# Chosen experts and last graph layer of a small graph network: norms in two passes, node mean by products, one bias row, merged weights, counts scaled ahead

## The chip, the cores and the metric

The kernel runs on one core of a Trainium2 chip. The metric is the device time of one launch in microseconds (us), median of the runs. The core has five engines that work side by side and meet at semaphores: TensorE (PE: matrix products and transposes; PEld is its weight load), VectorE (DVE), ScalarE (ACT), GpSimd (POOL) and SyncE (SP, which only issues DMAs here). SBUF is the on-chip memory, PSUM the memory that TensorE writes to; all data of the parts below is 32-bit.

## The reference, cut to what matters

x has 625 nodes of 256 numbers. Eight blocks follow, each `x = x + block(layernorm(x))`: for L0 to L3 a graph layer and an expert layer. The change touches the end of the L2 graph layer, the L2 expert layer and the L3 graph layer.

```
# L2 graph layer (attention over edges), its end: y is 625x256
y = out + bias + xn                      # xn = layernorm(x)
x = x + ((y - mean(y)) / sqrt(var(y) + eps) * ln_w + ln_b)

# L2 expert layer: one choice of two experts for all nodes
xn = layernorm(x)
logits = mean_over_nodes(xn) @ Wr + br   # 8 numbers
rw = softmax(logits); scale = cap / load where load > cap; rw = softmax(rw * scale)
top_w, top_i = top_k(rw, 2); top_w = softmax(top_w)
out = sum_j top_w[j] * (gelu(xn @ W1[top_i[j]] + b1) @ W2[top_i[j]] + b2[top_i[j]])
x = x + layer_norm(out + xn, gamma, beta)

# L3 graph layer: a batch norm over the nodes, two products, then the graph convolution
xn = layernorm(x)
h = xn @ w1.T + b1
h = relu((h - mean_over_nodes(h)) * rsqrt(var_over_nodes(h) + eps) * gamma + beta)
xw = (h @ w2.T + b2) @ w_gcn.T
deg = edges into each node + 1;  dinv = rsqrt(deg)
out[n] = sum over edges m->n and m = n of xw[m] * dinv[m] * dinv[n]  + b_gcn
x = x + out
```

## The kernel before, in words

Nodes lie in T = 5 tiles of R = 125 partitions; X, Z, VS and CT are `[125, 5, ...]`. X is the residual, Z the normalised input. XT, QT and KT hold activations turned, two chunks (KC = 2) of 128 features by 625 nodes. CT holds the edge counts between nodes (source on the partition, destination along the row). H[0] and H[1] are PSUM banks 0 to 3, Y[0] and Y[1] banks 4 and 5, G0 and G1 banks 6 and 7.

There is no planner. Each engine has its own straight program, in the order written, and waits for semaphores: what stands behind a waiting instruction on its engine waits too. The helpers are these.

- `normalise` (lines 1216 to 1230, VectorE): statistics of each tile (L1219), their aggregate (L1222), variance plus eps (L1224, which raises ln_var), a wait for GpSimd's power -1/2 (L499, `ln_power`), and five tiles of subtract and scale (L1229), the last of which raises ln_out.
- `keep_warm(bank, n)` (L609): n products of the 128x128 unit matrix that nobody reads.
- `turn` (L594): a number of keep_warm, the wait for ln_out, and ten transposes of Z. ScalarE's `turned_in` (L1016) copies them to XT.
- `wide` (L601): products of 128 features by all 625 nodes, in slices of 512 and 113.

The order around the change, before:

1. L2 graph layer. 40 units of attention (5 tiles of 8 heads) run round TensorE, ScalarE, VectorE and GpSimd. After each tile VectorE divides the mix by its sum (L1299), adds the bias row (L1703), adds to Z (L1705) and takes statistics of Z (L1707).
2. `normal_add("l2o")`. Aggregate and variance, X plus the shift row over all tiles (L1715) while GpSimd takes the power, the five tiles of L1229, Z times the scale row (L1719), X plus Z (L1721). Then `normalise("l2f")` with five statistics of its own.
3. TensorE has 64 keep_warm (the warm argument of `turn`), then ten transposes, 5 keep_warm, ten small products with Wr (L754), and after VectorE's copy LG (L1729) five products with mean_of, a 125x125 matrix of 1/625 (L944). VectorE adds br2 (L1732) and goes through two softmaxes and a top-2 (L1736 to L1766). `picked` releases SyncE's loads of both experts' weights (L448 to L450). TensorE does 30 keep_warm meanwhile.
4. `experts(s)`, twice: four `wide` products, ScalarE's Gelu on each (L1178, after in_sel has both bias loads), and 20 products to Y (L772), which VectorE adds, weighted, into Z (`combine`, L1452). After both come five transposes of the dense weights (L951), five products with b2 (L956), five additions (L1783).
5. TensorE counts the degrees: 25 products of a 125x125 block of CT with one column of ones (L961), then 30 keep_warm. VectorE runs `normal_add("l2p")` with five statistics, deg (L1789) and `normalise("l3g")`, also with its own statistics.
6. L3 graph layer. `wide` with w1; ScalarE copies to QT with the bias (L1183); VectorE takes the statistics of QT (L1795, L1796) and the affine constants (`affine`, up to L1363); GpSimd raises both to -1/2; ScalarE's ReLU fills KT (L1186); `wide` with w2; ScalarE copies to QT (L1190); ten products with w_gcn (L982), scaled by dinv to VS (L1801); 25 products of CT blocks with VS (L990, five to a tile). VectorE adds the self loop, scales and adds b_gcn, and adds to X (L1806, L1808, L1810). Then `normalise("l3f")` with five statistics; TensorE has 24 keep_warm in its `turn`.

The last `sparse_experts("l3")` follows.

Of the kernel before, what the change touches and what calls it, by code (L numbers as in the profile page):

```python
# [77 lines left out]
class Steps:  # L78
# [9 lines left out]
    def wait(self):  # L88
        self.eng.wait_ge(self.sem, self.base + self.n)
# [10 lines left out]
def graph_network(nc, a, out):  # L100
    with ExitStack() as ctx:
# [77 lines left out]
        FBI = sb("FBI", [P, KC])  # L179
        LG = sb("LG", [R, T, EXPERTS])  # L180
# [168 lines left out]
        in_sel = sem("in_sel")  # L349
# [14 lines left out]
        LN = {k: i for i, k in enumerate(["l0g", "l0f", "l1g", "l1f", "l1n", "l2g", "l2o", "l2f", "l2p", "l3g", "l3f"])}  # L364
        TURN = {k: i for i, k in enumerate(["l0_0", "l0_1", "l0_2", "l0f", "l1g", "l1f", "l2g", "l2f", "l3g", "l3f"])}
# [37 lines left out]
        def _(sp):  # L403
# [54 lines left out]
        def _(pool):  # L458
# [122 lines left out]
            power(dinv[:, :], deg[:, :], R, bn_affine, LAYERS, bn_rstd)  # L581
# [5 lines left out]
        def _(pe):  # L587
# [303 lines left out]
            turn(Z, TURN["l0f"], ln_out, LN["l0f"] + 1, 30)  # L891
# [45 lines left out]
            turn(Z, TURN["l2g"], ln_out, LN["l2g"] + 1, 40)  # L937
# [11 lines left out]
            pe.wait_ge(routed, 3)  # L949
            for t in range(T):  # L950
                last = pe.transpose(G5[0:EXPERTS, t, 0:R], WD[:, t, :], ident[0:R, 0:R])  # L951
            last.then_inc(wt_ready, 1)
            pe.wait_ge(wt_done, 3)
            for t in range(T):
                pe.wait_ge(y_free, 2 * T + t + 1)
                pe.matmul(Y[t % 2][0:R, 0:D], WT[:, t, :], b2[:, 2, :], start=True, stop=True).then_inc(y_ready, 1)  # L956


            for t in range(T):
                for k in range(T):  # L960
                    last = pe.matmul(G0[0:R, t:t + 1], CT[:, k, t * R:(t + 1) * R], ones[:, 0:1],  # L961
                                     start=(k == 0), stop=(k == T - 1))
# [930 lines left out]
```

## Time and profile before

| what | us |
|---|---|
| median of 3 runs (lowest, highest) | 1266.85 (1265.69, 1270.77) |
| the profiled execution's own time | 1267.87 |
| its span, first to last instruction | 1265.6 |
| TensorE busy (share of the span) | 1130.0 (89%) |
| VectorE busy | 571.4 (45%) |
| ScalarE busy | 416.4 (33%) |
| GpSimd busy | 199.3 (16%) |
| mean granted TensorE clock | 0.916 |

The profile is of one execution. Times in rows count from the span's start. PEclk is the granted TensorE clock as a share of full speed: 1.00 is 2.4 GHz and 0.50 is 1.2 GHz; a figure between them is a stretch that holds both. The record count of a group of matmuls is twice the number of products in the code, and once the number of transposes; a few records can be missing. A row ends in square brackets with the idle time before it and the instruction that ended it.

### The profile page before, as it was taken

How to read it: one execution, taken by the hardware profiler on the slowest of the kernel's cores; microseconds unless marked ns; L12 is line 12 of the kernel's file. 1: busy time of each engine (PE TensorE's matmuls, PEld its weight loads, DVE VectorE, ACT ScalarE, POOL GpSimd, SP SyncE). 2: the span in 40 equal slices, each digit the busy share in tenths (PEclk: the TensorE clock that was granted, in tenths of full speed). 3: DMA queues.
4: the chain of work that ended last, by engine and by line, in shares of the span. 5: the costliest groups of instructions: out<-in, count | busy, mean ns of one | idle time of the engine just before them, and what ended most of it. 6: DMA issues, size and time to landing. Idle time of an engine off the chain costs nothing.

```text
span 1265.6 us, 21624 instructions
## 1 busy us (share of the span) xinstructions
PE 1130.0 (89%) x7848; PEld 973.7 (77%) x7848; DVE 571.4 (45%) x1764; ACT 416.4 (33%) x981; POOL 199.3 (16%) x182
## 2 busy tenths in 40 slices
PE   9999898989989999786899997976689978999995
PEld 9898575766779999665789996665588757888884
DVE  8998562534652002468620004167762425522223
ACT  1001572634533443068134441356611010122220
POOL 2000400000021002244030004155510000300003
PEclk9999999989989999879889999666678889899998
DMA  6000000000038997000099991000001000767772
GB/s 181 1 1 1 33 2 29 5 0 10 1 123 294 326 325 242 25 17 1 7 323 315 323 325 43 1 1 1 1 1 68 17 1 1 244 226 271 251 271 88
DMA packets 40984, 139.07 MB, mean 110 GB/s; under 512 B 9465, under 2 KB 24057, under 8 KB 29907
## 3 DMA queue, kind: packets, MB, share of 16 engines
q1 hardware_dynamic: 31744, 124.28, 28.2%
q0 software_dynamic: 9168, 13.83, 3.8%
q8 instruction: 45, 0.74, 0.2%
q14 instruction: 27, 0.22, 0.1%
HBM read 125.42 MB, written 12.61 MB: 109 GB/s over the span
## 4 chain that ended last, share of the span: by engine, by line
PE 73%; DVE 13%; POOL 3%; ACT 3%; DMA 3%; issue 3%; POOLq 0%; SPq 0%; DVEq 0%; ACTq 0%
PE PS L862 16%; PE PS L883 12%; PE PS L660 7%; PE PS L609 7%; PE PS L624 6%; PE PS L601 6%; PE PS L674 5%; PE PS L650 3%; POOL VS L519 3%; PE PS L725 2%; DVE WA L1322 2%; DMA slot_results<-row_space 1%; PE PS L772 1%; PE PS L906 1%; PE PS L810 1%
## 5 line engine op out<-in xcount | busy, mean ns | idle before, releaser
L862 PE MATMUL PS<-XB,WA 128*128 128x128 f32 (+1 forms) x1904 | 236.1, 283 | 3.3 <-ACT XB L1106 1.0
L862 PEld LDWEIGHTS PS<-XB,WA 128*128 128x128 f32 (+1 forms) x1904 | 227.1, 189 | 14.8 <-issue 7.2
L883 PE MATMUL PS<-WB,HT 128*128 128x256 f32 x748 | 173.5, 382 | 0.0
L609 PE MATMUL PS<-ident 128*128 128x128 f32 x1112 | 151.5, 303 | 5.3 <-POOL ident L464 2.2
L883 PEld LDWEIGHTS PS<-WB,HT 128*128 128x128 f32 x748 | 136.7, 190 | 21.6 <-issue 5.8
L609 PEld LDWEIGHTS PS<-ident 128*128 128x128 f32 x1112 | 147.8, 218 | 6.9 <-issue 2.2
L660 PE MATMUL PS<-ident,WB 125*125 125x125 f32 x600 | 111.6, 325 | 39.7 <-DVE WA L1322 26.7
L660 PEld LDWEIGHTS PS<-ident,WB 125*125 125x125 f32 x600 | 88.9, 220 | 59.9 <-issue 56.9
L1124 ACT ACTIVATE HT<-PS,WA 128x128 f32<-128x128 f32 x272 | 85.0, 364 | 141.4 <-PE PS L862 141.3
L1616 DVE COPY row_space<-PS 128x256 f32<-128x256 f32 x45 | 19.1, 425 | 238.2 <-PE PS L883 237.0
L1034 ACT ACTIVATE WB<-WB,nmx 125x625 f32<-125x625 f32 x120 | 97.5, 812 | 78.5 <-DVE nmx L1316 46.6
L624 PE MATMUL PS<-HT 125*125 125x313 f16 x800 | 109.5, 298 | 3.3 <-DVE HT L1248 2.8
L624 PEld LDWEIGHTS PS<-HT 125*125 125x125 f16 x800 | 106.8, 137 | 5.9 <-DVE HT L1248 3.4
L537 POOL TENSOR_TENSOR KT<-LNC,HT 125x625 f32<-125x625 f32 x60 | 83.8, 1399 | 100.9 <-DVE mx L1313 43.1
L519 POOL DMA_INDIRECT VS<-slot_results,POSL x30 | 36.9, 1229 | 376.2 <-DMA slot_results<-row_space 367.9
L674 PE MATMUL PS<-WA,VS 125*64 125x125 f32 (+1 forms) x1200 | 77.4, 327 | 4.0 <-ACT WA L1043 3.1
L674 PEld LDWEIGHTS PS<-WA,VS 125*64 125x64 f32 (+1 forms) x1200 | 62.3, 151 | 12.4 <-ACT WA L1043 4.0
L1043 ACT ACTIVATE WA<-PS 125x625 f32<-125x625 f32 x80 | 55.2, 690 | 44.2 <-PE PS L660 44.2
L1313 DVE CUSTOM_DVE_ANT_0 WB<-PS,LNC 125x625 f32<-125x625 f32 x60 | 48.6, 809 | 43.7 <-PE PS L650 40.4
L1119 ACT ACTIVATE SG<-PS 128x128 f32<-128x128 f32 x102 | 28.2, 277 | 115.7 <-PE PS L862 115.7
L1247 DVE TENSOR_SCALAR HT<-iota_n,row_space 125x626 f16<-125x626 f16 x160 | 61.7, 386 | 0.8 <-PE PS L624 0.5
L1593 DVE TENSOR_TENSOR HT<-PS,SG 128x128 f32<-128x128 f32 x102 | 29.6, 291 | 70.2 <-ACT SG L1119 70.2
(289 smaller groups left out, 1267.7 us busy)
## 6 DMA issues: line engine op xcount, KB each, us to landing
WB<-in_l_w SPq DMA_DIRECT2D x34, 1024.0 KB
WA<-in_l_w SPq DMA_DIRECT2D x17, 1364.0 KB, 6.3
WA<-in_l_w SPq DMA_DIRECT2D x17, 1030.0 KB, 5.7
WA<-in_l_w SPq DMA_DIRECT2D x17, 1028.0 KB, 5.7
WB<-in_l_w SPq DMA_DIRECT2D x17, 640.0 KB
slot_results<-row_space SPq DMA_DIRECT2D x45, 128.0 KB, 5.6
row_space<-slot_rows SPq DMA_DIRECT2D x42, 128.0 KB, 2.2
slot_rows<-KT SPq DMA_DIRECT2D x1, 2176.0 KB, 21.9
```

The costliest lines, as they stand in the source:

```text
L519: pool.indirect_dma_start(VS[:, t, k * D:(k + 1) * D], None, YS, bass.IndirectOffsetOnAxis(ap=POSL[:, t, k:k + 1], axis=0))\
L537: nc.gpsimd.tensor_tensor(SC[k % 2], lnc[:, t, 0:N], HT[0:R, (4 if name == "l1" else 0) + h, :], ALU.add).then_inc(source_terms, 1)
L601: last = pe.matmul(slot[0:rows_out, lo:lo + w], lhs[c], rhs[c][:, lo:lo + w], start=(c == 0), stop=(c == len(lhs) - 1))
L609: pe.matmul(bank, ident[:, :], ident[:, :], start=True, stop=True)
L624: last = pe.matmul(PS[0:R, bank, 0:HALF], OHD[:, n % RING, t * R:(t + 1) * R], OHS[:, n % RING, 0:HALF], start=(b == 0), stop=(b == GROUP ...
L660: last = pe.transpose(G5[0:R, s, 0:R], PR[:, k % 2, s * R:(s + 1) * R], ident[0:R, 0:R])
L674: last = pe.matmul(YT[t % 2][j * dh:(j + 1) * dh, c, :], VS[:, s, h * dh:(h + 1) * dh], turned_probs(g * per + j, per)[:, s, :], start=(s ...
L862: last = pe.matmul(HB[j % 2][0:w, k * SLOTS:(k + 1) * SLOTS], WA[s][:, f * n1 + at:f * n1 + at + w], XB[:, s, f, :], start=(f == 0), stop= ...
L883: last = pe.matmul(YB[:, 0:D], HT[0:w, m, 0:SLOTS], WB[s][0:w, m * D:(m + 1) * D], start=(m == 0), stop=(m == len(hid) - 1))
L1034: act.activation(PR[:, k % 2, :], SM[:, k % 2, :], ACT.Exp, bias=nmx[:, k % 2:k % 2 + 1], accum_out=den[:, t, h:h + 1]).then_inc(prob, 1)
L1124: last = act.activation(HT[:, m, 0:SLOTS], HB[j % 2][:, k * SLOTS:(k + 1) * SLOTS], ACT.Gelu, bias=WA[s][:, 2048 + m:2049 + m])
L1247: v.tensor_scalar(OHD[:, n % RING, :], iota_n[0:R, 0:N + 1], dst_f[:, n:n + 1], None, ALU.is_equal)
```

## The change

- `Steps.wait(but)` can leave the newest steps out. `normalise` can raise a semaphore after each tile. OUTS numbers ln_out, since the two `normal_add` no longer use it.
- `normal_add` is written anew, per tile: Z = (Z - mean) * scale while the power is taken, then X = Z * rstd + X, each tile's statistics behind it. The shifts (ln_b, beta, b_gcn) are added to X, and bias2 to Z, by GpSimd ahead of time (`shift_residual`).
- The mean over nodes comes from products of Z with mean_of between the transposes, and one pair of products with Wr.
- b2 of the chosen experts: one transpose and one product inside the first expert, added to Z before `combine`. `combine` takes the statistics of Z in its second round.
- w2 and w_gcn of L3 are multiplied before `turn("l2f")` (transposes of w2, ScalarE copies, four products), the b2 row likewise; the l3_w load goes ahead of `ln_power("l2o")` on GpSimd's queue. The degree products move there too.
- GpSimd adds the self loops to CT and multiplies its rows by dinv during the L2 experts.
- L3: VectorE's statistics read PSUM, ScalarE's ReLU reads PSUM; one product instead of two; each tile ends in one instruction and its statistics.
- ScalarE runs a one-column Gelu before the first expert; in_sel is split in two.
- keep_warm: 64 before `turn("l2f")` and the 5 of `route` go, 8 stand after the merging; 14 are added before the L3 products.

```diff
+            def shift_residual(dst, name, wait, value):
+                pool.wait_ge(wait, value)
+                pool.tensor_tensor(dst, dst, over_tiles(row(name, D), D), ALU.add).then_inc(residual_ready, 1)
+            shift_residual(X[:, :, :], "ln_b", ln_out, OUTS["l2g"] + 1)
+            shift_residual(Z[:, :, :], "bias2", turned, 2 * TURN["l2g"] + 2)
             log_count_and_source("l2", LNC2)
-            for name in ["l2o", "l2f", "l2p"]:
-                ln_power(name)
             pool.dma_start(GQK[:, :, :, :], a["l3_w"]).then_inc(in_graph_w, 16)
+            pool.tensor_copy(AB[:, :, :], vcol("l3_b2", 0, 2).unsqueeze(2).broadcast_to([P, KC, R])).then_inc(b2_spread, 1)
+            ln_power("l2o")
+            ln_power("l2f")
+            shift_residual(X[:, :, :], "beta", ln_out, OUTS["l2f"] + 1)
+            power(dinv[:, :], deg[:, :], R, deg_known, 1, dinv_ready)
+            for s in range(T):
+                diag = slice(s * R, (s + 1) * R)
+                own.step(pool.tensor_tensor(CT[:, s, diag], CT[:, s, diag], ident[0:R, 0:R], ALU.add))
+            own.wait()
+            pool.wait_ge(dinv_ready, 1)
+            for s in range(T):
+                pool.tensor_scalar(CT[:, s, :], CT[:, s, :], dinv[:, s:s + 1], None, ALU.mult).then_inc(ct_scaled, 1)
+            ln_power("l2p")
             ln_power("l3g")
+            shift_residual(X[:, :, :], "b_gcn", ln_out, OUTS["l3g"] + 1)
...
# TensorE
-            turn(Z, TURN["l2f"], ln_out, LN["l2f"] + 1, 64)
-            route(2, TURN["l2f"])
-            pe.wait_ge(logits_sb, 1)
+            pe.wait_ge(tile_out, (LAYERS + 2) * T)
+            pe.wait_ge(in_graph_w, 160)
+            for m in range(KC):
+                for c in range(KC):
+                    last = pe.transpose(Y[m][:, D + c * 128:D + (c + 1) * 128], GQK[:, 1, c, m * 128:(m + 1) * 128],
+                                        ident[:, :])
+            last.then_inc(w2_turned, 1)
             for t in range(T):
-                last = pe.matmul(G0[0:R, 0:8], mean_of[:, :], LG[:, t, :], start=(t == 0), stop=(t == T - 1))
+                for k in range(T):
+                    last = pe.matmul(G1[0:R, 448 + t:449 + t], CT[:, k, t * R:(t + 1) * R], ones[:, 0:1],
+                                     start=(k == 0), stop=(k == T - 1))
+            last.then_inc(deg_ready, 1)
+            pe.wait_ge(w2_copied, KC)
+            pe.wait_ge(b2_spread, 1)
+            for m in range(KC):
+                for c in range(KC):
+                    pe.matmul(Y[m][:, 0:D], GVS[:, c, D + m * 128:D + (m + 1) * 128], GVS[:, c, 0:D],
+                              start=(c == 0), stop=(c == KC - 1))
+            for c in range(KC):
+                last = pe.matmul(Y[1][0:R, D:2 * D], AB[:, c, :], GVS[:, c, 0:D], start=(c == 0), stop=(c == KC - 1))
+            last.then_inc(merged, 1)
+            keep_warm(PS[:, 0, 0:128], 8)
+            for t in range(T):
+                if t < T - 1:
+                    pe.wait_ge(norm_tile, t + 1)
+                else:
+                    pe.wait_ge(ln_out, OUTS["l2f"] + 1)
+                for c in range(KC):
+                    last = pe.matmul(G0[:, c * R:(c + 1) * R], Z[:, t, c * 128:(c + 1) * 128], mean_of[:, :], ...)
+                if t == T - 1:
+                    last.then_inc(mean_ready, 1)
+                for c in range(KC):
+                    last = pe.transpose(H5[c][:, t, 0:R], Z[:, t, c * 128:(c + 1) * 128], ident[0:R, 0:R])
+            pe.wait_ge(mean_copied, 1)
+            for c in range(KC):
+                last = pe.matmul(G1[0:R, 0:EXPERTS], MIX[0][:, c, :], wr[:, 2, c, :], start=(c == 0), stop=(c == KC - 1))
             last.then_inc(mean_logits, 1)
-            keep_warm(PS[:, 3, 0:128], 30)
+            keep_warm(PS[:, 6, 256:384], 30)
...
+                    if s == 0 and m == 1:       # in experts(s), after the m-th wide product
+                        pe.wait_ge(routed, 3)
+                        pe.transpose(G5[0:EXPERTS, 0, 0:R], WD[:, 0, :], ident[0:R, 0:R]).then_inc(wt_ready, 1)
+                    if s == 0 and m == 3:
+                        pe.wait_ge(wt_done, 3)
+                        pe.matmul(G0[0:R, D:2 * D], WT[:, 0, :], b2[:, 2, :], start=True, stop=True).then_inc(bias_ready, 1)
...
-            pe.wait_ge(qk_done, 16 + 2)
-            pe.wait_ge(es_done, 12 + 2)
-            for m in range(KC):
-                wide(H[m], [GQK[:, 1, c, m * 128:(m + 1) * 128] for c in range(KC)], [KT[:, c, :] for c in range(KC)], P, qk_ready)
-            pe.wait_ge(qk_done, 18 + 2)
+            keep_warm(PS[:, 6, 256:384], 14)
             for t in range(T):
                 for c in range(KC):
-                    last = pe.matmul(Y[t % 2][0:R, 0:D], QT[:, c, t * R:(t + 1) * R], GVS[:, c, 0:D],
+                    if t == 0:
+                        pe.wait_ge(es_done, 12 + c + 1)
+                    last = pe.matmul(Y[t % 2][0:R, 0:D], KT[:, c, t * R:(t + 1) * R], GQK[:, 1, c, :],
...
# VectorE
+                    if s == 1:                  # in combine, after each tile
+                        dve.wait_ge(y_free, idx + 3)
+                        own.step(v.bn_stats(ST[:, t, :], acc[:, t, :]))
...
+            def normal_add(name, scale, shifted):
+                own.wait()
+                for t in range(T):
+                    own.step(v.bn_aggr(MV[:, t, :], ST[:, t, :]))
+                own.wait()
+                v.tensor_scalar(VE[:, 0:T], MV[:, :, 1], EPS, None, ALU.add).then_inc(ln_var, 1)
+                for t in range(T):
+                    own.step(v.scalar_tensor_tensor(Z[:, t, :], Z[:, t, :], MV[:, t, 0:1], scale, ALU.subtract, ALU.mult))
+                dve.wait_ge(residual_ready, shifted)
+                dve.wait_ge(ln_rstd, LN[name] + 1)
+                own.wait()
+                for t in range(T + 1):
+                    if t < T:
+                        own.step(v.scalar_tensor_tensor(X[:, t, :], Z[:, t, :], RS[:, t:t + 1], X[:, t, :], ALU.mult, ALU.add))
+                    if t >= 1:
+                        own.wait(1 if t < T else 0)
+                        own.step(v.bn_stats(ST[:, t - 1, :], X[:, t - 1, :]))
...
+            dve.wait_ge(bias_ready, 1)
+            for t in range(T):
+                own.step(v.tensor_tensor(Z[:, t, :], Z[:, t, :], G0[0:R, D:2 * D], ALU.add))
+            own.wait()
...
-                own.step(v.tensor_tensor(ON, Y[t % 2][0:R, 0:D], VS[:, t, 0:D], ALU.add))
-                own.wait()
-                own.step(v.scalar_tensor_tensor(ON, ON, dinv[:, t:t + 1], row("b_gcn", D), ALU.mult, ALU.add))
-                own.wait()
-                v.tensor_tensor(X[:, t, :], X[:, t, :], ON, ALU.add).then_inc(tile_out, 1)
+                v.scalar_tensor_tensor(X[:, t, :], Y[t % 2][0:R, 0:D], dinv[:, t:t + 1], X[:, t, :],
+                                       ALU.mult, ALU.add).then_inc(tile_out, 1)
+                dve.wait_ge(tile_out, 25 + t + 1)
+                own.step(v.bn_stats(ST[:, t, :], X[:, t, :]))
```

## Rows read from the trace of the kernel before

**Rows 1.** The page's part 4: share of the chain that ended last, by engine.
```profile
PE 73%; DVE 13%; POOL 3%; ACT 3%; DMA 3%; issue 3%; POOLq 0%; SPq 0%; DVEq 0%; ACTq 0%
```

**Rows 2.** The chain of waits from 900 us on: start, duration, engine, tile, line, records.
```profile
931.11 16.65 PE PS L609 x128
...
953.99 9.64 PE PS L609 x60
...
965.86 1.28 ACT L1178
...
1003.03 9.47 PE PS L961 x50
1012.50 9.42 PE PS L609 x60
...
1023.82 4.59 PE PS L601 x16
...
1034.02 6.69 PE PS L601 x16
...
1046.77 11.07 PE PS L990 x50
...
1064.77 1.29 PE PS L594 x10
```

**Rows 3.** The timeline of VectorE: start, duration, engine, line, operation, out<-in, count [idle].
```profile
932.51 0.43 DVE L1705 TENSOR_TENSOR Z<-Z,SG 125x256 f32<-125x256 f32 x1
...
933.98 0.17 DVE L1224 TENSOR_SCALAR VE<-MV 125x5 f32<-125x5 f32 x1
...
936.62 1.70 DVE L1229 TENSOR_SCALAR Z<-Z,MV,RS 125x256 f32<-125x256 f32 x5 [1.07 <-POOL RS L499]
...
941.41 1.73 DVE L1219 BATCH_NORM_STATS2 ST<-X 125x6 f32<-125x256 f32 x5
...
945.11 1.71 DVE L1229 TENSOR_SCALAR Z<-X,MV,RS 125x256 f32<-125x256 f32 x5 [1.28 <-POOL RS L499]
...
954.02 0.17 DVE L1732 TENSOR_TENSOR LG<-PS,rows 125x8 f32<-125x8 f32 x1 [1.76 <-PE PS L944]
...
1031.97 0.16 DVE L1363 TENSOR_TENSOR FBI<-vec,FBI 128x2 f32<-128x2 f32 x1
```

**Rows 4.** The timeline of TensorE: start, duration, line, operation, out<-in, records [idle].
```profile
788.00 2.35 PE L594 MATMUL PS<-ident,Z 125*128 125x125 f32 x10 [6.93 <-DVE Z L1229]
...
921.51 1.15 PE L660 MATMUL PS<-ident,WB 125*125 125x125 f32 x5 [0.17 <-DVE WA L1322]
...
989.69 8.81 PE L772 MATMUL PS<-WB,HT 128*125 128x256 f32 x40
```

**Rows 5.** Groups of GpSimd instructions by line: busy, mean ns of one | idle before.
```profile
L552 POOL TENSOR_SCALAR LNC<-C 125x626 f32<-125x626 f32 x5 | 9.6, 1919 | 0.4
```

**Rows 6.** Windows: stretch, length, busy (x) of PE, PEld, DVE, ACT, POOL; PEclk, DMA, GB/s.
```profile
794.00:796.00 2.00, 2.00 (x7) 1.52 (x6) 0.42 (x1) 0.00 (x0) 0.00 (x0) 0.50 0.00 0
796.00:798.00 2.00, 2.00 (x11) 1.75 (x10) 0.85 (x2) 0.00 (x0) 0.00 (x0) 1.00 0.00 0
...
1004.00:1005.00 1.00, 1.00 (x7) 1.00 (x8) 1.00 (x4) 0.00 (x0) 0.00 (x0) 0.60 0.00 0
...
1008.00:1012.40 4.40, 4.40 (x23) 4.40 (x23) 3.94 (x7) 0.00 (x0) 0.95 (x2) 0.50 0.38 119
...
1031.00:1032.00 1.00, 0.00 (x0) 0.00 (x0) 0.35 (x3) 0.00 (x0) 1.00 (x2) 0.75 0.02 8
...
1034.00:1038.20 4.20, 4.18 (x8) 2.13 (x8) 0.00 (x0) 0.00 (x0) 0.00 (x0) 0.50 0.01 4
```

**Rows 7.** SyncE's first expert load, and the landing times of the two WA loads.
```profile
958.84 0.34 SPq L448 DMA_DIRECT2D WA<-in_l_w  x1
...
DMA to landing us min/median/max: 4.0/4.1/4.3
```

**Rows 8.** The timeline of ScalarE at its copy of the w1 products.
```profile
1026.28 0.78 ACT L1183 ACTIVATE QT<-PS,vec 128x625 f32<-128x625 f32 x1 [2.51 <-PE PS L601]
```

More of the change, by code:

```diff
@@ L348, in graph_network @@
         scattered = sem("scattered")
-        in_sel = sem("in_sel")
+        in_sel = [sem(f"in_sel{k}") for k in range(2)]
+        residual_ready = sem("residual_ready")
+        norm_tile = sem("norm_tile")
+        mean_ready = sem("mean_ready")
+        mean_copied = sem("mean_copied")
+        bias_ready = sem("bias_ready")
+        b2_spread = sem("b2_spread")
+        w2_turned = sem("w2_turned")
+        w2_copied = sem("w2_copied")
+        merged = sem("merged")
+        merged_out = sem("merged_out")
+        deg_known = sem("deg_known")
+        dinv_ready = sem("dinv_ready")
+        ct_scaled = sem("ct_scaled")
         x_ready = sem("x_ready")
@@ L950, in _ @@
[L950 to L962, printed above, removed]
@@ L963, in _ @@
-            last.then_inc(deg_ready, 1)
-            turn(Z, TURN["l3g"], ln_out, LN["l3g"] + 1, 30)
+            turn(Z, TURN["l3g"], ln_out, OUTS["l3g"] + 1, 30)
             pe.wait_ge(xt_ready, 2 * TURN["l3g"] + 2)
@@ L1173, in _ @@
             act.activation(E2[:, 0:1], E2[:, 0:1], ACT.Exp).then_inc(route_exp, 1)
-            act.wait_ge(in_sel, 32)
+            act.activation(scrap[:, :], half[:, 0:1], ACT.Gelu)
             for s in range(2):
+                act.wait_ge(in_sel[s], 16)
                 for m in range(len(HID2)):
@@ L1214, in _, with normalise @@
             dve.wait_ge(iota_ready, 1)
-            def normalise(name, src, dst, tiles=T, meanwhile=None):
+            def normalise(name, src, dst, tiles=T, each=None):
                 for t in range(T - tiles, T):
@@ L1230, in normalise @@
                                            ALU.subtract, ALU.mult)
+                    if t < T - 1 and each is not None:
+                        last.then_inc(each, 1)
                 last.then_inc(ln_out, 1)
@@ L1702, in add_bias_and_input @@
             def add_bias_and_input(t):
-                own.step(v.tensor_tensor(ON, ON, row("bias2", D), ALU.add))
-                own.wait()
+                if t == 0:
+                    dve.wait_ge(residual_ready, 2)
                 v.tensor_tensor(Z[:, t, :], Z[:, t, :], ON, ALU.add).then_inc(tile_out, 1)
@@ L1766, in _ @@
             own.step(v.tensor_tensor(TW[:, 0, 1:2], TW[:, 0, 0:1], E2[:, 0:1], ALU.mult))
+            dve.wait_ge(picked, 1)
+            own.step(v.tensor_copy(IF[:, 0, :], I8[:, 0, 0:2]))
             own.wait()
-            dve.wait_ge(picked, 1)
-            for t in range(1, T):
-                own.step(v.tensor_copy(TW[:, t, :], TW[:, 0, :]))
-                own.step(v.tensor_copy(I8[:, t, :], I8[:, 0, :]))
+            for j, dst in enumerate([OH0, WD]):
+                own.step(v.tensor_scalar(dst[:, 0, :], iota8[:, 0, :], IF[:, 0, j:j + 1], TW[:, 0, j:j + 1],
+                                         ALU.is_equal, ALU.mult))
@@ L1785, in _ @@
-            normal_add("l2p", row("gamma", D), row("beta", D), T)
-            dve.wait_ge(deg_ready, 1)
-            own.step(v.tensor_scalar(deg[:, :], G0[0:R, 0:T], 1.0, None, ALU.add))
+            normal_add("l2p", row("gamma", D), 3)
+            normalise("l3g", X, Z, 0)
+            for c in range(KC):
+                dve.wait_ge(qk_ready, 16 + c + 1)
+                own.step(v.bn_stats(FST[:, c, 0, :], H[c][:, 0:500]))
+                own.step(v.bn_stats(FST[:, c, 1, :], H[c][:, 500:N]))
@@ new lines, in _ @@
+            own.wait()
+            v.tensor_scalar(FVE[:, :], FMV[:, :, 1], EPS, None, ALU.add).then_inc(bn_var, 1)
+            own.step(v.tensor_tensor(FSH[:, :], FMV[:, :, 0], vcol("l3_b1", 0, 2), ALU.add))
+            own.wait()
+            own.step(v.tensor_tensor(FSH[:, :], vcol("l3_b1", 0, 2), FSH[:, :], ALU.subtract))
+            dve.wait_ge(bn_rstd, LAYERS)
+            own.step(v.tensor_tensor(FSC[:, :], vcol("l3_g", 0, 2), FRS[:, :], ALU.mult))
+            own.wait()
+            own.step(v.tensor_tensor(FBI[:, :], FSH[:, :], FSC[:, :], ALU.mult))
```

114 lines of the change are left out of this document (53 added, 61 removed).

## Prediction

> **What bounds the kernel now.** I read the page's chain by engine first: TensorE holds 73% of it [rows 1], so a shorter VectorE chain pays only where TensorE isn't late as well. The chain of waits in order of time [rows 2] then gives the bound of each step between the last attention tile and the last expert layer, 931.11 to 1064.77 us. The reader is to see that three steps end on warm-up products: 64 until 947.76, 30 until 963.63, 30 until 1021.92. The last third is bound by its waits: TensorE has 4.59 us of products from 1023.82, then nothing until 1034.02, and the same products then take 6.69 us. VectorE's timeline [rows 3] tells how early the real input was there: ln_out rose at 945.11 + 1.71 = 946.82, only 0.9 us before the 64 warm-ups ended.
>
> **Part by part**, in the profiled execution's own time.
>
> *Attention.* The bias addition (0.43 us and a start-to-start of 0.46) leaves VectorE in each tile. In the four tiles inside the attention it doesn't buy 0.46: TensorE is in its own products beside it and waited just 0.17 us for VectorE after them [rows 4]. Bounds 0 and 0.46 a tile; I take 0.13, **-0.5**. GpSimd's two early shifts (1280 elements a partition, 3.9 us each at the rate of its 626-element operation [rows 5]) fall before the attention's first unit, where GpSimd has nothing else.
>
> *A, to the logits.* VectorE [rows 3]: Z is complete at 932.51 + 0.43 - 0.46 = 932.5, variance 1.6 us later as before. The centring of five tiles (five times 0.34 and a tail, 1.9 us) stands beside the power. From the variance to the next step it was 936.62 - 933.98 = 2.64 us, 1.07 of them waiting for GpSimd behind VectorE's long addition; with the longer centring I take 2.9. The ten interleaved instructions at 0.34 to 0.36 and two bubbles are 3.8 us, against 4.75 for three passes plus 1.73 for statistics. ln_out comes near 943.7, 3 us earlier.
>
> But TensorE now has its own list from 932.5 on: 4 transposes (0.9), 50 degree records, 12 records of merging, 16 of warm-up, then 30 records of mean and transposes. Its clock decides. It was at 1.2 GHz when attention ended (the first of the 64 warm-ups ran slowly). In the degree products it fell within 1004 to 1005 and was still at 1.2 GHz from 1008 to their end [rows 6]; the 60 records of warm-up behind them took 9.42 us, at 0.20 and 0.12 a record some 5 us of them still at 1.2 GHz [rows 2]. So I take the degree products wholly at 1.2 GHz: 0.20 us a record from the window 1008 to 1012.4 (22 starts in 4.4 us), 10.0 us, to 943.5. Merging: 40 records of 256 columns in 8.81 us [rows 4] are 0.22 each at 2.4 GHz, so 12 at 1.2 GHz take 5.1 us, to 948.6. The clock came up 4.2 us into such work (1034.0 to 1038.2) [rows 6], so the rest is fast: 8 warm-ups at 0.23 are 1.9, mean and transposes 30 x 0.12 = 3.5, to 954.0. VectorE copies (0.45), two products (0.75), and br2 is added at 955.2 instead of 954.02: **+1.2**. VectorE's 3 us are thus hidden behind TensorE, and this step costs. Nothing hides the degree products; the upper bound adds 0.9 us for missing records.
>
> The Trainium skill (TensorE: Matmul & The Clock Gate, "What's actually happening") has it that the clock is gated by how busy TensorE has been recently, activity releasing it. By that rule a TensorE that is busy without a gap in the degree products would be released during them. The trace doesn't agree: the window from 1008 to 1012.4 is busy throughout and stands at 0.50. What the rule would give is rival R1.
>
> *B, choice to first expert.* The softmax chain is unchanged. The 30 warm-ups took 9.64 us, half of them at the low clock; with the clock up from the merging on they would take 6.9. Then the expert's weights bind: issued at 958.84, landed 4.1 us later [rows 7], 963.0. With +1.2 - 0.5 they land at 963.7, so the expert starts at 963.7 against 963.63: A, attention and B together **+0.2** (nothing is made of the shorter warm-up).
>
> *C, experts.* The Gelu table load, 1.28 us on the chain at 965.86, goes to the idle time before. TensorE had two products in hand, so the two experts differed by 0.3 us only: -0.3. The transpose (0.15) and the b2 product (0.44) come in: +0.6. VectorE's five additions, 2.4 us after it, end before TensorE wants its third Y buffer 3.5 us after it. **+0.3**. GpSimd's load is one power (1.2), 5 diagonals and 5 x 1.92 [rows 5], some 13 us, between 961 and 975; it is needed at about 1020, and costs from 9 us an operation on.
>
> *D, last Y to the end of the w1 products.* Before: 998.5 to 1023.82 + 4.59 = 1028.4, 29.9 us, all on TensorE (b2, degrees, 30 warm-ups). Now VectorE binds: last addition to 999.0, statistics 0.45, aggregate and variance 0.7, 2.8 to the power's use, 3.8 for the tiles, 2.0 to the second power, 1.71 to ln_out: 1010.45. The 30 warm-ups, now right behind the experts at 2.4 GHz, end at 1005.4. TensorE then stands idle for 5 us, and in the idle stretch that began at 1028.4 its clock fell at 1031.5 [rows 6]. Transposes, copy and the w1 products take 6.65 us if it didn't fall (1021.76 to 1028.41, the transposes alone 1.29 in the row at 1064.77) and up to 10.2 if it stays low as long as in the same sequence of the L2 graph layer, whose transposes began at 788.00 behind a gap of 6.93 us and whose clock rose at 796 [rows 4, 6]. I take 9.3: end at 1019.8. **-8.6**, from -11.3 to -7.8.
>
> *E, w1 products to the CT products.* Before 1028.4 to 1046.77, 18.4 us. Now: statistics straight from PSUM and constants, 3.7 us with ScalarE's copy ahead of them (1028.4 to 1031.97 + 0.16), 2.9 without its 0.78 [rows 8], ReLU 0.8 and 0.8, then the single product chain: 9 of ten products behind the second ReLU at 0.44 = 4.0, latency 0.2, addition and start 0.6. Sum 9.3. **-9.1**. The second w1-like product (6.69) and its copy are what goes; VectorE's small steps stay. The 14 warm-ups (3.2 us) fill a wait of 3.8, so the clock should stay. If PSUM statistics are slower, by what VectorE loses on PSUM elsewhere (0.48 against 0.43), this is 0.1.
>
> *F, to the next layer.* CT products as before (11.07). Behind them the last tile takes 1.0 us instead of 3.2, so ln_out comes 4.7 us after them. But the 24 warm-ups take 5.5 us from there, against 1064.77 - 1057.84 = 6.9: **-1.4**, the rest hidden.
>
> Sum: +0.2 + 0.3 - 8.6 - 9.1 - 1.4 = -18.6 us. 1267.87 - 18.6 = 1249.3; that execution is 1.0 above the median of 1266.85, so the median would be **1248.3**.
>
> **Rivals.** *R1, the clock rises during the degree products*, 5 us behind their start at 932.6, as behind warm-ups. Then degrees end at 941.1 (20 records at the low clock, 30 at 0.12), merging 943.8, warm-ups 945.6, logits added at 950.4: 4.8 better than taken, and the weights' landing follows. 1243.5. Against it: the degree window at 0.50. For it: before that fall TensorE had also stood idle for short pieces, so the cause of the fall may lie there. Chance 0.17.
>
> The Trainium skill's page TensorE: Matmul & The Clock Gate, in the section named above, would have it that way.
>
> *R2, TensorE stays warm over the gap in D* and A is as I have it: 1245.6. For: it falls 3.1 us into one gap, and I have only an idle time of 5.0. Chance 0.15.
>
> *R3, the folded parts don't overlap as counted*: the two-pass tiles run with full latency between dependent instructions (0.46 start to start instead of 0.35, twice), the power starts only after the centring (another 1.0), the first expert's additions stop TensorE. +1.1 +1.1 +1 +1 = 1252.5. Chance 0.10.
>
> *R4, slower than before.* TensorE's clock, low after the degree products, doesn't come back for the experts. The place is 963 to 998: 35 us of products would become 70, +35 - 18.6, so 1283. It decides from 18.6 us of such work at the low clock on. For it: the new gap before the weights land, about 1.5 us. Against it: the clock came back during the second set of w products after a longer gap, 4.2 us from their start [rows 6]. Chance 0.03.
>
> **How the numbers follow.** Forecast 0.55, R1 0.17, R2 0.15, R3 0.10, R4 0.03. The likeliest one's own range, from A's missing records and D's ends, is 1246 to 1250.5. R1 with D's better end is 1240.8, R3 1252.5. 1243 to 1253 leaves out R4 and the low tail of R1. Differences under 0.5% (6.3 us) this measurement can't tell from none. Only R4 is slower; a loss of 12 us elsewhere, which no row points to, would be needed for no change: faster 0.95, same 0.02, slower 0.03.
>
> **What would show it.** A: PEclk 0.50 through the degree products and logits added about 1 us later than 954.02 less 0.5; R1 shows 1.00 from 938. B: TensorE idle before the first expert product, released by the WA load. C: no table load behind the first product. D: TensorE idle about 5 us before the transposes, about 12 us from last Y to transposes, and PEclk 0.50 behind them. E: 9.3 us from the last w1 product to the first CT product, PEclk 1.00. F: transposes right behind warm-ups. The prediction is wrong if D and E together bring less than 15 us, or if a stretch before 930 or after 1067 differs by over 2 us.

## The result, and the profile after

The changed kernel took 1253.28 us (median of 4, 1249.07 to 1255.32) beside 1268.81 (median of 4) for the kernel before: a ratio of 0.9884 (95% interval 0.9856 to 0.9913). A second measurement of the same two kernels gave 1247.72 (5 runs, 1244.22 to 1249.91) beside 1267.04: 0.9851 (0.9823 to 0.9880), which by the ratio is 18.9 us less, against 15.5 between the medians of the first. The predicted time was 1248.3 from a time before of 1266.85, a ratio of 0.9853. The first measurement thus lies 0.3 us above the range, the second 0.6 below the forecast.

The page's share of the chain that ended last, by engine, after; in [rows 1] TensorE had the same first place:

```profile
PE 74%; DVE 13%; POOL 3%; ACT 3%; DMA 3%; issue 3%; POOLq 0%; SPq 0%; DVEq 0%; ACTq 0%
```

The timeline of TensorE, after (start, duration, line, operation, out<-in, records, [idle and what ended it]). It answers to [rows 2, 4]:

```profile
937.63 1.11 PE L987 MATMUL PS<-ident,GQK 128*128 128x128 f32 x4 [1.42 <-DVE Z L1772]
938.54 10.50 PE L992 MATMUL PS<-ones,CT 125*125 125x1 f32 x50
948.90 3.76 PE L999 MATMUL PS<-GVS 128*128 128x256 f32 x8
952.46 1.91 PE L1002 MATMUL PS<-GVS,SG 128*125 128x256 f32 x4
954.16 2.18 PE L645 MATMUL PS<-ident 128*128 128x128 f32 x16
956.18 0.61 PE L1012 MATMUL PS<-mean_of,Z 125*128 125x125 f32 x4
...
969.17 4.55 PE L637 MATMUL PS<-XT,WA 128*128 128x512 f32 x16 [1.83 <-DMA WA<-in_l_w]
...
996.07 8.81 PE L815 MATMUL PS<-WB,HT 128*125 128x256 f32 x40
1004.71 6.86 PE L645 MATMUL PS<-ident 128*128 128x128 f32 x60
1016.22 2.35 PE L630 MATMUL PS<-ident,Z 125*128 125x125 f32 x10 [4.65 <-DVE Z L1291]
1019.35 6.33 PE L637 MATMUL PS<-XT,GQK 128*128 128x512 f32 x16 [0.78 <-ACT XT L1078]
1025.51 3.30 PE L645 MATMUL PS<-ident 128*128 128x128 f32 x28
1029.44 4.91 PE L1043 MATMUL PS<-GQK,KT 128*125 128x256 f32 x20 [0.63 <-ACT KT L1253]
1034.87 11.06 PE L1052 MATMUL PS<-VS,CT 125*125 125x256 f32 x50 [0.52 <-DVE VS L1885]
1045.76 5.52 PE L645 MATMUL PS<-ident 128*128 128x128 f32 x48
1051.12 1.23 PE L630 MATMUL PS<-ident,Z 125*128 125x125 f32 x10
```

The reader is to see three things. The degree and merging products (938.54 to 954.37) and 8 warm-ups stand ahead of the mean products with no idle time between. Between the last warm-up at 1011.6 and 1016.22 TensorE waits for VectorE, and the transposes behind take 2.35 where [rows 2] has 1.29. And there is one set of w1-like products (1019.35) where [rows 2] has two.

The same in VectorE's timeline, after, to be read against [rows 3]:

```profile
946.70 1.70 DVE L1291 TENSOR_SCALAR Z<-X,MV,RS 125x256 f32<-125x256 f32 x5 [1.28 <-POOL RS L516]
...
960.58 0.17 DVE L1808 TENSOR_TENSOR LG<-PS,rows 125x8 f32<-125x8 f32 x1 [0.69 <-PE PS L1022]
...
1014.46 1.70 DVE L1291 TENSOR_SCALAR Z<-X,MV,RS 125x256 f32<-125x256 f32 x5 [1.29 <-POOL RS L516]
```

ln_out is ready at 948.40, 7.8 us before TensorE comes to its mean products at 956.18.

Windows of the changed kernel (stretch, length, busy (x) of PE, PEld, DVE, ACT, POOL; PEclk, DMA, GB/s), to be read against [rows 6]:

```profile
942.00:948.00 6.00, 6.00 (x30) 6.00 (x31) 4.62 (x19) 0.00 (x0) 1.16 (x1) 0.50 0.00 1
949.00:954.00 5.00, 5.00 (x13) 4.01 (x13) 0.00 (x0) 0.00 (x0) 2.36 (x1) 0.50 0.00 0
955.00:956.00 1.00, 1.00 (x12) 1.00 (x11) 0.00 (x0) 0.34 (x2) 0.00 (x0) 1.00 0.00 0
...
1011.00:1016.00 5.00, 0.57 (x6) 0.38 (x4) 3.61 (x15) 0.00 (x0) 1.17 (x1) 1.00 0.00 0
1016.00:1017.00 1.00, 0.78 (x4) 0.78 (x5) 0.17 (x1) 0.00 (x0) 0.76 (x1) 0.54 0.00 0
1017.00:1022.00 5.00, 4.22 (x11) 2.35 (x10) 0.00 (x0) 1.39 (x2) 2.14 (x1) 0.50 0.01 3
```

The clock was low through degrees and merging, and low again behind the gap in D. By the 0.54 of the window 1016 to 1017 it fell at about 1016.1, 4.5 us into the gap.

All stages in one table, each from its first to its last instruction in the timelines of one profiled execution (us). "Stage 0" is the start to the power in the L2 graph layer's norm, "att" the attention, A to F are the prediction's steps, "tail" is the rest to the issue of the output's DMA, some 7 us before the end of the span:

| kernel | 0 | att | A | B | C | D | E | F | tail |
|---|---|---|---|---|---|---|---|---|---|
| before | 785.0 | 112.8 | 22.9 | 9.5 | 35.0 | 29.9 | 18.4 | 6.9 | 193.6 |
| before, again | 785.3 | 112.1 | 22.9 | 9.5 | 35.0 | 29.9 | 18.4 | 6.9 | 193.3 |
| after | 789.2 | 113.6 | 24.4 | 8.6 | 35.7 | 20.8 | 9.2 | 5.2 | 194.9 |
| after, again | 784.9 | 111.4 | 24.5 | 8.5 | 35.7 | 20.9 | 9.2 | 5.2 | 194.1 |

(The gather before att took 33.3, the CT products between E and F 11.1 in each; both are left out of the table.) From A to F the two profiles of the changed kernel are 18.75 and 18.65 us below the first one of before. What differs between the two profiles of the changed kernel lies outside the change: 4.4 us in stage 0, 2.2 in the attention, 0.8 in the tail.

### The profile page after: what moved, and what is told of

Same layout as the page of the kernel before. It is cut to its first block, busy times and chain, and to the rows that moved or that the text cites. A ratio compares the mean times of both kernels' runs of the same rounds, so it can differ in the third digit from the quotient of the medians.

```text
span 1253.2 us, 21390 instructions
## 1 busy us (share of the span) xinstructions
PE 1117.5 (89%) x7736; PEld 962.9 (77%) x7736; DVE 559.2 (45%) x1745; ACT 415.4 (33%) x983; POOL 220.9 (18%) x197
## 4 chain that ended last, share of the span: by engine, by line
PE 74%; DVE 13%; POOL 3%; ACT 3%; DMA 3%; issue 3%; POOLq 0%; SPq 0%; DVEq 0%; ACTq 0%
PE PS L905 16%; PE PS L926 12%; PE PS L696 8%; PE PS L660 6%; PE PS L637 6%; PE PS L645 5%; PE PS L710 5%; PE PS L686 3%; POOL VS L536 3%; PE PS L761 2%; DMA slot_results<-row_space 2%; DVE WA L1386 2%; PE PS L853 1%; PE PS L815 1%; PE PS L949 1%
## 5 line engine op out<-in xcount | busy, mean ns | idle before, releaser
L645 PE MATMUL PS<-ident 128*128 128x128 f32 x1018 | 133.1, 295 | 5.3 <-POOL ident L481 2.2
L645 PEld LDWEIGHTS PS<-ident 128*128 128x128 f32 x1018 | 129.8, 210 | 7.3 <-issue 2.2
## 6 DMA issues: line engine op xcount, KB each, us to landing
slot_rows<-KT SPq DMA_DIRECT2D x1, 2176.0 KB, 22.9
```

The costliest lines, as they stand in the source:

```text
L645: pe.matmul(bank, ident[:, :], ident[:, :], start=True, stop=True)
```

## The experiments

The experiments were measured on three chips; the kernel before took 1267.04 us beside before_again, after_again, deg_reduce and deg_moved, 1265.79 beside warm48, unmerged, three_pass and best, and 1265.56 in a single run beside no_warm14 and no_early_gelu. What an experiment is worth is therefore read by stage, from one profile each; A to F of the changed kernel are 103.9 us.

**Both kernels once more**, unchanged, to separate the change from the execution.

> The kernel before once more, for a second profile of it. Theory S (scatter: the missing 3 us lie outside the changed stretch and come and go from one execution to the next): its stretch from the start to the power of the L2 graph layer's norm, 785.0 us in the first profile, differs from that by up to 3 us either way. Theory L (the changed program is longer in code it does not touch, by layout or code position): 785.0 within 0.5 us, and only the changed kernel is at 789.

> The changed kernel once more, with five rounds. Theory S: the stretch to the L2 graph norm's power is again within 3 us of 785, not necessarily 789.2; the changed stretch, from that power to the first transposes of the last layer, is again 261.9 us (1051.1 - 789.2) against 279.8 of before, 17.9 less; ratio about 0.986 (-17.5 us). Theory L: the early stretch is 789 again and the ratio 0.988 again (-15 us).

Measured: 1266.61 (one run) and 1247.72. GpSimd's power in the L2 graph layer's norm (start, duration), the mark that ends stage 0, in the second profile of before:

```profile
785.31 1.20 POOL L499 TENSOR_TENSOR RS<-VE,half 125x5 f32<-125x5 f32 x1 [7.99 <-DVE VE L1224]
```

in the first of the changed kernel, with its next two operations:

```profile
789.23 1.20 POOL L516 TENSOR_TENSOR RS<-VE,half 125x5 f32<-125x5 f32 x1 [8.23 <-DVE VE L1288]
792.25 2.89 POOL L596 TENSOR_TENSOR X<-X,rows 125x1280 f32<-125x1280 f32 x1 [1.82 <-DVE Z L1291]
...
938.88 1.36 POOL L516 TENSOR_TENSOR RS<-VE,half 125x5 f32<-125x5 f32 x1 [15.05 <-DVE VE L1785]
```

and in the second:

```profile
784.87 1.20 POOL L516 TENSOR_TENSOR RS<-VE,half 125x5 f32<-125x5 f32 x1 [8.13 <-DVE VE L1288]
```

The same program reached it at 789.23 and at 784.87. Over the 12 profiles of this study it stood between 781.6 and 789.9; the two of before are 785.0 and 785.3, the ten of changed kernels 781.6, 782.4, 782.5, 784.9, 785.1, 785.4, 788.9, 789.2, 789.5 and 789.9, on both sides of them. The 4 us of the first profile are scatter of executions. The two profiles of before lie 0.3 us apart and would not have shown it; the 11 timed runs of the kernel before, 1262.48 to 1271.32, have a spread of that size. The attention scatters as well: 111.1 to 111.6 in most variants, 113.0 and 113.6 in two profiles, 110.4 in that of the best version.

**The degrees on VectorE** (deg_reduce). Do the degree products cost A its time, or VectorE's chain?

```diff
 # TensorE
-for t in range(T):
-    for k in range(T):
-        last = pe.matmul(G1[0:R, 448 + t:449 + t], CT[:, k, t * R:(t + 1) * R], ones[:, 0:1], ...)
-last.then_inc(deg_ready, 1)
 # VectorE, behind the choice of experts
-dve.wait_ge(deg_ready, 1)
-v.tensor_scalar(deg[:, :], G1[0:R, 448:448 + T], 1.0, None, ALU.add).then_inc(deg_known, 1)
+own.step(v.tensor_reduce(deg[:, :], C[:, :, 0:N], AX.X, ALU.add))
+own.wait()
+v.tensor_scalar(deg[:, :], deg[:, :], 1.0, None, ALU.add).then_inc(deg_known, 1)
```

> The changed kernel, but the node degrees come from one VectorE reduction of the counts (destination on the partition) while TensorE is in the first expert; the 25 degree products are gone from TensorE. If the degree products at 1.2 GHz bind the step to the logits, merging follows the transposes at once (at 1.2 GHz, to about 945), ln_out of the norm binds, the logits are added about 8.8 us earlier, and the time falls by 8.5 to 9 us against the changed kernel. Rival: they only fill time (the norm's chain or the weights' landing sets the choice anyway): under 2 us. Rival 2: GpSimd's scaling, now 3 us later, is awaited at the products with CT: a gain of 6 or less with a wait there.

Measured: 1240.31 (5 runs), 0.9802 (0.9774 to 0.9830). A took 15.5 us, 8.9 less; D took 22.1, 1.3 more. From A to F that is 96.2, 7.6 less, and the time is 7.4 less than that of after_again, where 8.5 to 9 were expected. TensorE's timeline of this kernel:

```profile
932.85 3.78 PE L994 MATMUL PS<-GVS 128*128 128x256 f32 x8 [0.75 <-ACT GVS L1226]
...
940.53 0.71 PE L1007 MATMUL PS<-mean_of,Z 125*128 125x125 f32 x4 [0.40 <-DVE Z L1286]
...
1003.79 7.59 PE L637 MATMUL PS<-XT,GQK 128*128 128x512 f32 x16 [0.78 <-ACT XT L1073]
```

The mean products are released by VectorE after 0.40 us of idle time: VectorE now binds A, and its gain is no longer hidden. The w1 products at 1003.79 took 7.59 instead of 6.33, the 1.3 us of D: PEclk was 0.50 until 1009.9, 9.3 us from the start of the transposes, where it was 6.7 in the changed kernel behind the same gap of 4.65 us. Why for longer is not shown.

**The degrees later** (deg_moved): behind the logits, in place of 20 of the 30 warm-ups.

```diff
 # TensorE
-for t in range(T): ... G1[0:R, 448 + t:449 + t] ...   # the 25 products, from ahead of the merging
...
-keep_warm(PS[:, 6, 256:384], 30)
+keep_warm(PS[:, 6, 256:384], 10)
+for t in range(T):
+    for k in range(T):
+        last = pe.matmul(G0[0:R, 500 + t:501 + t], CT[:, k, t * R:(t + 1) * R], ones[:, 0:1], ...)
+last.then_inc(deg_ready, 1)
```

> The changed kernel, but the 25 degree products stand after the logits, in the place of 20 of the 30 warm-ups, where TensorE waits for the expert weights in any case and is at 2.4 GHz. If the clock stays up: they take 6 us, the choice comes 8.8 us earlier, the time falls by 8.5 us. If it falls during them, as it did in the kernel before: they take up to 10 us, the experts begin late by 1 to 3 us and at 1.2 GHz for some 5 us, and the gain is 3 to 5 us only. Rule of the busy clock: it stays up, 8.5.

Measured: 1246.18 (6 runs), 0.9816 (0.9784 to 0.9848). A is 15.5 as well, C is 38.3, 2.6 more. From A to F that is 97.6, 6.3 less: between the 8.5 of a clock that stays up and the 3 to 5 of one that falls. Its six times lie in two groups, 1237.45 and 1239.17 and four from 1246.18 to 1246.59, so the median alone says little. TensorE's timeline of this kernel at the moved products and the first expert's:

```profile
952.00 5.99 PE L1022 MATMUL PS<-ones,CT 125*125 125x1 f32 x50
958.42 7.16 PE L637 MATMUL PS<-XT,WA 128*128 128x512 f32 x16 [0.43 <-DMA WA<-in_l_w]
```

and its windows:

```profile
952.00:956.00 4.00, 4.00 (x40) 4.00 (x38) 2.45 (x15) 1.99 (x5) 0.00 (x0) 1.00 0.16 22
956.00:957.00 1.00, 1.00 (x10) 1.00 (x11) 0.00 (x0) 0.00 (x0) 0.00 (x0) 0.94 0.68 270
957.00:963.00 6.00, 5.57 (x14) 3.45 (x15) 0.24 (x2) 0.00 (x0) 4.55 (x7) 0.50 0.78 295
963.00:964.00 1.00, 1.00 (x3) 0.38 (x2) 0.00 (x0) 0.78 (x1) 1.00 (x2) 0.65 0.02 8
```

The products began at 2.4 GHz and took 5.99 us, 0.12 a record, where they had taken 10.50. But TensorE was busy without a gap from 952 on and its clock fell at 956.9, and the first expert's products paid 7.16 instead of 4.55. In the changed kernel the clock didn't rise during these products (after, 942 to 948), and here it fell among them.

The Trainium skill (TensorE: Matmul & The Clock Gate, "What's actually happening") lets the clock follow how busy TensorE is; these two windows, busy throughout and at 0.50 or falling, don't agree with it.

**More warm-ups in D** (warm48): `turn(Z, TURN["l3g"], ln_out, OUTS["l3g"] + 1, 30)` becomes `..., 48)`, which fills the gap of 4.65 us. R2 had TensorE stay warm over the gap; here it stays warm because the gap is closed.

> The changed kernel with 48 instead of 30 warm-up products before the L3 transposes, to end 0.5 us before ln_out. If the gap of 4.65 us is what drops the clock there: PEclk 1.00 in transposes and w1 products, 2.35 + 6.33 become 1.23 + 4.58, and the stretch from the last expert product to the end of the w1 products is 18.0 instead of 20.8 us: 2.8 us less. Rival: the clock falls for another reason, or the longer list delays the transposes: 0, or up to 1 more.

Measured: 1245.16 (4 runs), 0.9829 (0.9795 to 0.9863). D took 18.1, 2.8 less. TensorE's timeline:

```profile
999.80 9.65 PE L645 MATMUL PS<-ident 128*128 128x128 f32 x85
1010.09 1.29 PE L630 MATMUL PS<-ident,Z 125*128 125x125 f32 x10 [0.63 <-DVE Z L1291]
...
1012.21 4.58 PE L637 MATMUL PS<-XT,GQK 128*128 128x512 f32 x16 [0.83 <-ACT XT L1078]
```

and its window over both, at 2.4 GHz throughout:

```profile
1008.00:1013.00 5.00, 3.54 (x26) 2.81 (x25) 1.70 (x5) 1.27 (x2) 3.18 (x2) 1.00 0.00 0
```

**The weights not merged** (unmerged): no transposes of w2, no merging products, no bias product; the second set of w1-like products with ScalarE's bias copy comes back behind the 14 warm-ups.

```diff
+pe.wait_ge(es_done, 12 + 2)
+for m in range(KC):
+    wide(H[m], [GQK[:, 1, c, m * 128:(m + 1) * 128] for c in range(KC)],
+         [KT[:, c, :] for c in range(KC)], P, qk_ready)
+pe.wait_ge(qk_done, 16 + 2)
...
-last = pe.matmul(Y[t % 2][0:R, 0:D], KT[:, c, t * R:(t + 1) * R], GQK[:, 1, c, :],
+last = pe.matmul(Y[t % 2][0:R, 0:D], QT[:, c, t * R:(t + 1) * R], GVS[:, c, 0:D],
```

> The changed kernel without the merging: w2 and w_gcn are applied one after the other again, with the copy between, and the 12 + 4 records of the merging are gone from the step to the logits. By the terms: the stretch from the last w1 product to the CT products is 7.4 us longer (16.6 instead of 9.2; at 2.4 GHz the w2 products are 4.6, copy 0.8, and what overlapped before), and the step to the logits is 5.7 to 6 us shorter, so the merging's net worth is only 1.5 us. Rival: without the merging's products the clock comes up later, after the logits, so the step to the logits shortens by less than 4 and the merging is worth 3.5 or more.

Measured: 1252.84 (4 runs), 0.9879 (0.9842 to 0.9916). A took 19.9 (4.5 less; 5.7 to 6 expected), E 15.1 (5.9 more; 7.4 expected), C 37.4 (1.7 more). In E the second set took 4.58 us where before it took 6.68:

```profile
1025.89 4.58 PE L636 MATMUL PS<-KT,GQK 128*128 128x512 f32 x16 [1.39 <-ACT KT L1233]
```

The row behind the 1.7 us is the first expert's products, which are the same work as at 969.17 after:

```profile
963.27 6.23 PE L636 MATMUL PS<-XT,WA 128*128 128x512 f32 x16 [1.88 <-issue]
```

and its window, the clock falling, by its 0.61, some 0.6 us after that wait:

```profile
963.00:967.00 4.00, 3.73 (x8) 1.98 (x9) 0.00 (x0) 0.00 (x0) 3.90 (x4) 0.61 0.91 310
```

Merging so gains 5.9 and costs 4.5 where TensorE is slow: 1.4 us. From A to F unmerged took 106.9, 3.0 more; the difference is the expert's clock, and whether the merging has to do with that is not shown (no_early_gelu, below, keeps the merging and has the same 1.7 us).

**The norm in three passes** (three_pass): `normal_add` goes back to subtract and scale after the power, a product with the scale, the addition to X, and five statistics; all else stays.

> The changed kernel with the norm of normal_add in the old three passes and with statistics of their own behind them; the shifts stay with GpSimd. Each of the two norms is 2.6 us longer. If TensorE's list hides VectorE before the logits, the first costs nothing and only the second shows: 2.6 us more in all, in the stretch behind the experts. Rival: both show, 5 us.

Measured: 1256.23 (5 runs), 0.9916 (0.9883 to 0.9948). A is unchanged at 24.5, D 23.5 (2.7 more). VectorE's timeline of this kernel in A:

```profile
939.81 1.71 DVE L1291 TENSOR_SCALAR Z<-X,MV,RS 125x256 f32<-125x256 f32 x5 [1.28 <-POOL RS L516]
...
951.84 0.17 DVE L1807 TENSOR_TENSOR LG<-PS,rows 125x8 f32<-125x8 f32 x1 [0.69 <-PE PS L1022]
```

and TensorE's in D, where the gap grew from 4.65:

```profile
1009.55 2.35 PE L630 MATMUL PS<-ident,Z 125*128 125x125 f32 x10 [6.62 <-DVE Z L1291]
```

From the start of ln_out to the logits it is 12.0 us here and 13.9 after: ln_out came about 2 us later in A, and the logits did not. The two-pass norm pays in D alone, and its share there is 2.0 us, by which the gap grew, not the 2.6 expected; the other 0.7 is the w1 products, which took 7.05 instead of 6.33 behind the longer gap.

**Without the 14 warm-ups of E** (no_warm14): the line `keep_warm(PS[:, 6, 256:384], 14)` goes.

> The changed kernel without the 14 warm-ups behind the w1 products. Read by stage, not by its one time. If they are what keeps the clock: it falls some 3 us into the wait of 3.8 us, and the ten products behind the ReLU, 4.9 us, take up to 4 us more. Rival: the wait is just too short for the clock to fall before the products begin, and the stretch from the last w1 product to the CT products stays at 9.2 us.

Measured: 1258.18 in one run beside 1265.56, with a stage 0 of 788.9. E took 10.7, 1.5 more:

```profile
1028.76 6.43 PE L1042 MATMUL PS<-GQK,KT 128*125 128x256 f32 x20 [3.77 <-ACT KT L1252]
```

Its window behind the idle time:

```profile
1028.00:1029.00 1.00, 0.24 (x1) 0.24 (x2) 0.00 (x0) 1.00 (x2) 0.00 (x0) 1.00 0.00 0
1029.00:1030.00 1.00, 1.00 (x3) 0.53 (x3) 0.00 (x0) 0.47 (x1) 0.00 (x0) 0.61 0.00 0
```

The clock did not fall in the idle time of 3.77 us but about 0.5 us behind its end, and the products took 6.43 instead of 4.91. The warm-ups are worth 1.5 us, less than the 4 us allowed for, but not nothing.

**Without the early Gelu** (no_early_gelu): the line `act.activation(scrap[:, :], half[:, 0:1], ACT.Gelu)` goes, so the table is loaded behind the first expert product again.

> The changed kernel without ScalarE's one-column Gelu ahead of the experts. Read by stage. The table load of 1.28 us then stands behind the first product again; by the term of the prediction the experts take 0.3 us more (36.0 instead of 35.7). Rival: 1.3 us more, since the transpose and the b2 product have used up what TensorE had in hand; or nothing.

Measured: 1245.09 in one run beside 1265.56, stage 0 781.6. C took 37.4, 1.7 more. The table load is on ScalarE, 1.28 us long, but TensorE's first products before it were slow already:

```profile
957.85 6.23 PE L637 MATMUL PS<-XT,WA 128*128 128x512 f32 x16 [1.90 <-DMA WA<-in_l_w]
```

with PEclk 0.50 in its window 959 to 961. That row, 6.23 instead of 4.55, is the whole of the 1.7 us, and it is the same in unmerged, which keeps the early Gelu: here the load cost nothing of its own. What it costs when the first products run at 2.4 GHz is not shown. A took 23.1 in this run, 1.3 less, though the edit stands behind it: the clock rose 3.1 us into the merging products instead of 5.7. From A to F it is thus 104.4, 0.5 more than after.

**The best version**: deg_reduce with the 48 warm-ups.

> Degrees by one VectorE reduction and 48 warm-ups before the L3 transposes together. If the two are independent: 8.9 us and 2.8 us less than the changed kernel, about 1237 to 1238 us at 1267 of before, the changed stretch 248.8 us. Rival: the clock's level behind the gap differs from run to run, then 1240.

Measured: 1232.75 (6 runs: four between 1231.3 and 1232.8, two at 1244.1 and 1245.3), 0.9766 (0.9722 to 0.9810) of the kernel before, below every other kernel's median here. A 15.5, D 18.0. From A to F it took 92.4, 11.5 less than after, against the 11.7 expected. Its timeline of TensorE:

```profile
950.35 4.55 PE L637 MATMUL PS<-XT,WA 128*128 128x512 f32 x16 [2.00 <-DMA WA<-in_l_w]
...
985.89 10.88 PE L645 MATMUL PS<-ident 128*128 128x128 f32 x96
997.40 1.29 PE L630 MATMUL PS<-ident,Z 125*128 125x125 f32 x10 [0.63 <-DVE Z L1286]
...
999.52 4.58 PE L637 MATMUL PS<-XT,GQK 128*128 128x512 f32 x16 [0.83 <-ACT XT L1073]
```

From the L2 norm's power to the last transposes it is 247.0 us, against 279.8 before and 261.9 (259.7 again) after. Its power in stage 0 stood at 782.53, 2.5 us early, and its attention took 110.4, so 3 to 4 us of its time are scatter; 1237 to 1238 had been expected.

## Why the prediction was right, and where it failed

| step | predicted | measured (after, again) | what decided |
|---|---|---|---|
| attention | -0.5 | +0.8, -1.4 | scatter; two profiles can't tell 0.5 |
| A | +1.2 | +1.5, +1.6 | TensorE at 1.2 GHz; VectorE hidden by 7.8 us |
| B | -0.5 | -0.9, -1.0 | landing of the expert's weights |
| C | +0.3 | +0.7, +0.7 | transpose and b2 product |
| D | -8.6 | -9.1, -9.0 | VectorE's chain, then the low clock |
| E | -9.1 | -9.2, -9.2 | one set of products instead of two, and the clock kept up |
| F | -1.4 | -1.7, -1.7 | the last warm-ups |

(B's -0.5 is the +0.2 for attention, A and B together, less their -0.5 and +1.2.) The sum was -18.6, of which -18.1 from A to F; the two profiles of the changed kernel show -18.7 there, and the repeated measurement 18.9 less in all. That the sum is so near is in part luck: A and C cost 0.7 us more than predicted, and B, D, E and F gained 1.3 us more.

*A* went as argued: degree products 10.4 us (10.0 predicted), merging 5.3 (5.1), then 2.4 GHz. deg_reduce and three_pass show the other half of the step: VectorE's gain was hidden there, and taking the degrees away brings it out, 8.9 us at once. When the clock rises is not fixed, though: 5.7 us into the merging products here, 3.1 in no_early_gelu. R1 is false: PEclk is 0.50 throughout, and in deg_moved it falls within such products without any idle time ahead, so the fall in the kernel before need not have come from its idle pieces.

*B and C.* The weights were taken to land 4.1 us behind their load's issue; they landed 3.8 and 3.7 us behind it (issue at 965.38, first product at 969.17). C has the transpose and the b2 product about as counted, but not the -0.3 of the table load: before, the first expert took 17.58 us (963.47 to 981.05) and the second 17.45 (to 998.50), so by this comparison the load cost 0.1. The rows' own lengths, 9.11 and 8.80, differ by the 0.3 that was taken, but the first overlaps the end of the warm-ups.

*D* was sized on the gap (5.0 predicted, 4.65 measured) and on the clock falling in it. warm48 shows that term alone: 2.8 us, where the prediction allowed 2.7 (11.3 less 8.6). R2 is false, since the clock fell before the gap ended, but its price was right.

*E* was put down to the second set of products and its copy. unmerged gives them 5.9 us of the 9.2. Of the other 3.3, 2.1 are the same products run at 2.4 GHz (4.58 instead of 6.68), and 1.1 the shorter idle time ahead of them (4.5 from the end of the w1 products, where before it was 5.6), in which the statistics and the ReLU now read PSUM.

*VectorE's chain* was a little quicker than counted: the power took 1.36 us from 938.88 between the centring instructions, and the next step began 2.3 us after the variance instead of 2.9. R3 is false. *R4* is false as stated, though what it feared happens in part: behind the idle time before the first expert product the clock fell in unmerged and no_early_gelu (idle 1.88 and 1.90 us; 4.55 became 6.23) and not in seven other profiles (idle 1.73 to 2.00). It came back each time, and cost 1.7 us and not 35.

*The GpSimd shifts* took 2.89 us each and not 3.9; the gather behind them took 33.3 us as before, so they are hidden, as argued.

**The step that failed** is the last one, from terms to a range: "the likeliest one's own range, from A's missing records and D's ends". It took the rest of the kernel as fixed, and carried one execution's offset from the median over to the other kernel. The rest of the kernel scatters: stage 0 by 8 us over 12 profiles, on work that the change doesn't touch. In the first profile of the changed kernel all that lies outside A to F was 6.4 us longer than in the one of before, which took the gain from 18.75 us to the 12.4 between their spans. My sign for a wrong prediction, "if a stretch before 930 or after 1067 differs by over 2 us", did occur, and the repeat showed it to be scatter and not an effect. With some 3 us either side for it the range would have reached 1256. What makes stage 0 scatter is open. It isn't one place: between GpSimd's powers at about 45, 345, 521, 616 and 785 us the stretches took 298.3 to 302.6, 175.3 to 179.2, 93.0 to 94.7 and 168.2 to 171.2 us over the 12 profiles.

## What to carry to other kernels

When a change shortens one engine's chain and gives another engine new work in the same wait, cost both lists with the clock that each will run at; here the 3.5 us by which ln_out came earlier in A were worth nothing behind 10 us of narrow products, and the same sums on VectorE, where it had time, brought 8.9 us in A and 7.6 from A to F. Where a step ends on an engine that waits for a shorter chain than before, look at once for the gap that the shortening opens: 18 more warm-up products were worth 2.8 us. And a range needs the scatter of the unchanged code in it. The timed runs of the kernel before hint at it before anything is built (the three at hand lay 5.1 us apart); a second profile need not (here 0.3 us).

## What the runs showed of the hardware

Through products of 125 x 125 by one moving column TensorE's clock stayed at 1.2 GHz though they followed each other without a gap (6 us in one window), and it fell to that 4.9 us into a run of them that had begun at 2.4 GHz. It rose 3.1 to 6.1 us into the products that came behind them. A record of them took 0.21 us at the one level and 0.12 at the other, so a column of one costs about as much as the 128 of a warm-up product.

With TensorE idle the clock fell 4.5 us into the gap of 4.65 in the changed kernel, 3.7 us into the same gap in deg_reduce, and 0.5 us behind the end of a gap of 3.77 in no_warm14. Behind an idle time of 1.9 us it fell in unmerged and no_early_gelu, and behind 1.7 to 2.0 us it didn't in seven others; what tells these apart is open.
